# Attention: scores masked into a negated minimum, the output bank emptied first in its step, the residual sum on GpSimd

### What is the reference?

```python
def _L1_ffn_ref(x, ln_w, ff_ln_w, wq, wk, wv, wo, wg, w1, w3, w2):
    ...
    h = _rms(x, ln_w)
    q = (h @ wq).reshape(B, S, NHEADS, HEAD_DIM)
    ...
# second layer, at the end of reference():
x = x + _L1_ffn_ref(_layernorm(x, axis=-1), L1_ffn_ln_w, ...)
```

### What was edited?

VectorE's masked reduction now scales the masked scores by -1/8 and keeps the minimum, so that its result is the bias itself; the separate multiply and its semaphore are gone, and the exponential takes scale -1. The add of xd to X is gone from front. In post only X2 = xd + bank 2 is left, and post is called at the start of step 3, ahead of masked; the mean square stays where post stood. X + X2 is one add on GpSimd in step 3, and the store of X to the stream waits for it.

```diff
@@ -441,7 +440,7 @@
                              X[:, 4 * s:4 * s + 4, :]).then_inc(acc_in[0], 16)
 
             def stream_out1(b):
-                sp.wait_ge(wo_taken, b + 1)
+                sp.wait_ge(x_sum, b + 1)
                 sp.dma_start(acc[1][0][ds(b * P, P), :], X[:, ds(b, 1), :].rearrange("p b l -> p (b l)"))\
                     .then_inc(acc_in[1], 16)
 
@@ -708,11 +707,18 @@
                             pattern=[[-1, P]], channel_multiplier=1).then_inc(consts, 1)
             root(3)
 
+            def x_plus_x2(b):
+
+                pool.wait_ge(wo_taken, b + 1)
+                xb = X[:, ds(b, 1), :].rearrange("p b l -> p (b l)")
+                g.tensor_tensor(xb, xb, X2[:], ALU.add).then_inc(x_sum, 1)
+
             def body(b):
                 for i in range(4):
                     if i == 2 and there(b - 2):
                         scatter(1, b - 2, 1, POS1, HR1, scattered1, (0, 1))
                     if i == 3 and there(b - 1):
+                        x_plus_x2(b - 1)
                         root1(b - 1)
                     if i == 0 and there(b + 1):
                         rope(b + 1, 0)
@@ -813,10 +819,10 @@
 
             def exps(b, i):
                 for par in range(2):
-                    act.wait_ge(nb_ready, b * 8 + (2 * i + par + 1))
+                    act.wait_ge(sm_taken, b * 8 + (2 * i + par + 1))
                     for q in range(4):
                         s = SM[i % 2][par][:, q, :]
-                        ins = a.activation(s, s, ACT.Exp, bias=nbias[i % 2][:, par, q:q + 1], scale=HD ** -0.5,
+                        ins = a.activation(s, s, ACT.Exp, bias=nbias[i % 2][:, par, q:q + 1], scale=-1.0,
                                            accum_out=rs[i % 2][:, par, q:q + 1])
                     ins.then_inc(ex_ready, 1)
 
@@ -1583,7 +1589,6 @@
                 need(dve, side_full, turned_h)
                 v.scalar_tensor_tensor(out=Hd, in0=xd, scalar=RMS[:, ds(b, 1)], in1=lnw_s, op0=ALU.mult, op1=ALU.mult)\
                     .then_inc(h_ready[1], 1)
-                v.tensor_tensor(xb, xb, xd, ALU.add).then_inc(f_res, 1)
 
             def rope(p, n):
                 dve.wait_ge(proj_full, p * 6 + (n + 1 if n < 4 else 6))
@@ -1613,12 +1618,11 @@
                     dve.wait_ge(s_full, b * 8 + (2 * i + par + 1))
                     settle(dve, dve_settled)
                     for q in range(4):
+
                         ins = v.tensor_tensor_reduce(SM[i % 2][par][:, q, :], PS[:, par, q * P:(q + 1) * P], maskneg,
-                                                     1.0, -3e38, ALU.add, ALU.max, mx[i % 2][:, par, q:q + 1])
+                                                     -(HD ** -0.5), 3e38, ALU.add, ALU.min,
+                                                     nbias[i % 2][:, par, q:q + 1])
                     ins.then_inc(sm_taken, 1)
-                    dve.wait_ge(sm_taken, b * 8 + (2 * i + par + 1))
-                    v.tensor_scalar(nbias[i % 2][:, par, :], mx[i % 2][:, par, :], -(HD ** -0.5), None, ALU.mult)\
-                        .then_inc(nb_ready, 1)
 
             def p_t(b, i):
                 dve.wait_ge(td_full, turned(b, 2 * i + 2))
@@ -1632,11 +1636,12 @@
             def post(b):
 
                 dve.wait_ge(wo_full, b + 1)
-                dve.wait_ge(f_res, b + 1)
-                xb = X[:, ds(b, 1), :].rearrange("p b l -> p (b l)")
+                need(dve, x_sum, b)
                 xd = XD[:, ds(b % 4, 1), :].rearrange("p b l -> p (b l)")
-                v.tensor_tensor(xb, xb, PS[:, 2, 0:D], ALU.add)
                 v.tensor_tensor(X2[:], xd, PS[:, 2, 0:D], ALU.add).then_inc(wo_taken, 1)
+
+            def mean_square(b):
+
                 dve.wait_ge(wo_taken, b + 1)
                 settle(dve, dve_settled)
 
@@ -1665,6 +1670,8 @@
                 for i in range(4):
                     prev = b if i else b - 1
                     coming = b + 1 if i else b
+                    if i == 3 and there(b - 1):
+                        post(b - 1)
                     if there(b):
                         masked(b, i)
                     if there(coming):
@@ -1673,7 +1680,7 @@
                         dve.wait_ge(side_taken, side(b, 4))
                         places(1, 1, RB[1]["RS"].rearrange("p b e -> p (b e)"), b - 2, HR1, POS1)
                     if i == 3 and there(b - 1):
-                        post(b - 1)
+                        mean_square(b - 1)
                     if i == 0 and there(b + 1):
                         rope(b + 1, 0)
                     if there(b + 1):
```

More of the change, by code:

```diff
@@ L228, in program @@
         OT = carve(SCR, o, 16, P); o += 16 * P
-        mx = [carve(SCR, o + 8 * i, 2, 4) for i in range(2)]; o += 16
         nbias = [carve(SCR, o + 8 * i, 2, 4) for i in range(2)]; o += 16
@@ L308, in program @@
         td_full, td_taken = sem("turned_full_for_dve"), sem("turned_taken_by_dve")
-        s_full, sm_taken, nb_ready, ex_ready = sem("s_full"), sem("s_masked"), sem("nbias_ready"), sem("exp_ready")
+        s_full, sm_taken, ex_ready = sem("s_full"), sem("s_masked"), sem("exp_ready")
         ri_ready, p_ready = sem("rinv_ready"), sem("p_normalized")
@@ L313, in program @@
         wo_full, wo_taken = sem("wo_full"), sem("wo_taken")
-        f_res, row_feat = sem("xd_added"), sem("row_features_ready")
+        x_sum, row_feat = sem("x2_added"), sem("row_features_ready")
         out_done = sem("out_done")
```

### Where does the old version spend its time?

The page is one execution under the profiler, slowest core; times in us unless marked ns, Lnnn a source line. Parts: engine busy times, 40 slices in busy tenths (PEclk is TensorE's granted clock), DMA queues, the critical chain, the costliest instruction groups (busy, mean ns, idle before and its releaser), DMA issues.

```text
span 1425.0 us, 25213 instructions
## 1 busy us (share of the span) xinstructions
PE 1214.4 (85%) x5472; PEld 739.4 (52%) x5473; DVE 864.4 (61%) x3028; ACT 513.9 (36%) x1765; POOL 676.5 (47%) x551
## 2 busy tenths in 40 slices
PE   4996996999289847999999999999999639999992
PEld 2443563666144424566666665566666415555551
DVE  6988443344558847787777777777777323333332
ACT  3000220333110004655555555555556213333331
POOL 5772242455357433455545554555554314545451
PEclk9998888999779969999999999999999759999996
DMA  8346125566844120000000000000000444555557
GB/s 271 109 133 199 47 78 136 86 101 99 226 138 125 46 68 1 5 17 13 18 19 19 19 16 15 19 19 19 19 20 21 157 94 77 87 88 87 89 86 207
DMA packets 100484, 110.27 MB, mean 77 GB/s; under 512 B 9313, under 2 KB 96225, under 8 KB 100193
## 3 DMA queue, kind: packets, MB, share of 16 engines
q1 hardware_dynamic: 77792, 79.54, 18.6%
q0 software_dynamic: 21216, 28.93, 12.5%
q10 hardware_dynamic: 1440, 1.40, 0.5%
HBM read 65.69 MB, written 48.34 MB: 80 GB/s over the span
## 4 chain that ended last, share of the span: by engine, by line
PE 76%; DVE 9%; issue 5%; DMA 4%; ACT 2%; SPq 2%; POOL 1%; DVEq 0%; POOLq 0%; ACTq 0%
PE PS L1073 14%; PE PS L1134 11%; PE PS L940 8%; PE PS L1190 7%; PE PS L1109 7%; PE PS L1167 4%; PE PS L939 4%; PE PS L1157 3%; PE PS L1179 3%; PE PS L1040 3%; PE PS L1143 2%; DVE SCR L1616 2%; PE PS L1065 2%; PE PS L1082 2%; PE PS L1028 2%
## 5 line engine op out<-in xcount | busy, mean ns | idle before, releaser
L654 POOL DMA_INDIRECT stream<-SCR,row_tokens x114 | 176.9, 1552 | 207.9 <-ACT SCR L806 169.6
L1134 PE MATMUL PS<-WREG,SCR 128*128 128x512 f32 x384 | 196.2, 639 | 29.6 <-DVE X L1639 29.0
L1073 PE MATMUL PS<-WREG,SCR 128*128 x472 | 207.6, 562 | 8.9 <-issue 4.7
L819 ACT ACTIVATE SCR<-SCR 128x128 f32<-128x128 f32 x512 | 198.1, 392 | 21.2 <-DVE SCR L1620 21.0
L637 POOL DMA_INDIRECT rows_by_expert<-SCR,POS x96 | 95.1, 990 | 144.8 <-DVE POS L1426 111.2
L693 POOL TENSOR_TENSOR SCR<-SCR 128x512 f32<-128x512 f32 x128 | 136.3, 1086 | 45.2 <-DVE SCR L1630 45.2
L1549 DVE COPY SCR<-PS 128x256 f32<-128x256 f32 (+1 forms) x116 | 49.1, 423 | 177.2 <-PE PS L1082 177.2
L685 POOL TENSOR_TENSOR SCR<-SCR 128x512 f32<-128x512 f32 x64 | 81.4, 1272 | 114.2 <-DVE SCR L1601 113.9
L1616 DVE CUSTOM_DVE_ANT_0 SCR<-PS,SCR 128x128 f32<-128x128 f32 x512 | 117.6, 283 | 14.4 <-PE PS L1157 13.9
L1073 PEld LDWEIGHTS PS<-WREG,SCR 128*128 128x128 f32 x472 | 81.0, 191 | 82.2 <-issue 65.4
L1134 PEld LDWEIGHTS PS<-WREG,SCR 128*128 128x128 f32 x384 | 69.9, 202 | 94.8 <-issue 53.3
(11 more groups left out here) (185 smaller groups left out, 2158.6 us busy)
## 6 DMA issues: line engine op xcount, KB each, us to landing
SCR<-rows_by_expert SPq DMA_DIRECT2D x120, 136.5 KB, 2.1
WREG<-in_w SPq DMA_DIRECT2D x32, 256.0 KB, 3.0
WREG<-in_gu SPq DMA_DIRECT2D x16, 352.0 KB
stream<-zrow SPq DMA_DIRECT2D x2, 2176.0 KB, 12.3
WOR<-toeplitz SPq DMA_DIRECT2D x32, 128.0 KB, 2.1
X<-stream SPq DMA_DIRECT2D x8, 512.0 KB, 7.1
SCR<-stream SPq DMA_DIRECT2D x8, 512.0 KB, 8.0
WREG<-in_w SPq DMA_DIRECT2D x2, 2048.0 KB, 11.2
```

What stands on the lines that cost most here:

```text
L654: g.indirect_dma_start(out=acc[n][u][:, :], out_offset=bass.IndirectOffsetOnAxis(ap=ids[u][:], axis=0), in_=yt[u], in_offset=None, compute ...
L819: ins = a.activation(s, s, ACT.Exp, bias=nbias[i % 2][:, par, q:q + 1], scale=HD ** -0.5, accum_out=rs[i % 2][:, par, q:q + 1])
L1073: ins = mm(PS[:, 2 + u, 0:2 * inter], xTt[u][:, k, :], up[:, k, ds(e, 1), :].rearrange("p e j -> p (e j)"), start=(k == 0), stop=(k == 1))
L1134: ins = mm(PS[:, 2 if c in (0, 4) else 3, :], hT[:, k, :], w[:, k, :], start=(k == 0), stop=(k == 1))
```

### What were the times without the change?

| | |
|---|---|
| median of 3 runs | 1421.59 us (1420.95 to 1427.4) |
| profiled execution | 1426.6 us, span 1425.0 us |
| TensorE busy | 1214.4 us, 85% of the span |
| VectorE busy | 864.4 us, 61% |
| ScalarE busy | 513.9 us, 36% |
| GpSimd busy | 676.5 us, 47% |
| masked scores (L1616, DVE) | 512 instructions, 283 ns mean |
| query, key and value projections (L1134, PE) | 196.2 us busy, 29.6 us idle ahead of them |

### Faster or slower?

Run time went down by 3.5%.

The changed kernel takes 1373.8 us (median of 4 runs, 1369.73 to 1376.62) against 1422.43 us before, a ratio of 0.9651 with a 95% interval of 0.9621 to 0.9682: 48.6 us less. The profiled execution took 1372.48 us, its span is 1370.9 us.

The account below looks back on a forecast made before the run. The prediction took TensorE to set the attention loop's pace. From 1421.6 us it took off 28.6 us of waiting and 12 us of clock, less 3 us for new waits, 38 us in all: 1384 us, between 1373 and 1398 us.

Parts of the forecast that it names:

- TensorE sets the pace of the loop, its one wait is for the output bank, and the change takes it away whole: Attention loop: TensorE's only sizeable wait is the query projection's, for VectorE to empty the output bank; nearly all should go.
- The wait gives back 28.6 us: Query projection in the attention loop: TensorE waits for the output bank 13 times, 28.6 us in all, nearly all regained.
- The lower clock behind the wait gives back 12 of an estimated 14 us: TensorE in the loop: granted clock of 0.98, 0.98 and 0.95 loses an estimated 14 us; some 12 us come back.
- 3 us are lost again to new short waits: Attention loop: 3 us set against the gain, as VectorE and GpSimd have less time for rotation and normalization each step.
- The sum, 28.6 + 12 - 3 = 38 us: Whole kernel: idle time plus clock less new short waits gives 38 us, from 1421.6 to 1384 us.
- Order and lighter VectorE work as one remedy: VectorE: without the X add and ahead of masking, the freeing add empties the bank 1.7 us before TensorE asks.
- GpSimd's extra add is free: GpSimd gains one 256-wide add a batch, beside work that no row shows on TensorE's path.
- The other side: Masked reduction's minimum form takes twice 0.28 us, holding VectorE 2.2 us more each step: near 1440 us; slower overall, chance 0.03.

### Why the prediction found the cause and fell short of the gain

The main cause of the measured gain is that TensorE no longer waits for VectorE to empty the output bank in step 3 of the attention loop, and no longer runs at a lower clock behind most of those waits. Before, it waited about 2.15 us in each of 13 sequences; a sequence here is the time from one output projection to the next. After, it is busy for 99.77 of 100 us at a granted clock of 1.00, and a sequence takes 33.52 us instead of 35.94 or 37.52 us. Five idle additions on VectorE, ahead of the add that frees the bank, put a wait of 2.54 us back in the changed kernel; with nothing else changed but the order of that add and the masking, they brought it to 1430.55 us, above the 1422.43 us of the kernel before.

- *TensorE sets the pace of the loop, its one wait is for the output bank, and the change takes it away whole.* Right. The add that frees the bank ended 1.7 us before TensorE came for it, as forecast.
- *The wait gives back 28.6 us.* The idle time went as forecast, but it was not the whole price. A wait costs its length and a restart: in five kernels with waits of 0.71 to 2.54 us a sequence at the full clock was 33.78 to 33.80 us plus the wait, against 33.52 us without one. That is 0.28 us, 13 times, 3.6 us that the idle time of the profile does not hold and that the forecast put at nothing.
- *The lower clock behind the wait gives back 12 of an estimated 14 us.* The mechanism was right and the estimate better than what was taken of it. Nine of twelve sequences before were some 1.6 us longer, 14.4 us in all, and all of it came back: the granted clock in the loop is 1.00 now. The Trainium skill, TensorE: Matmul & The Clock Gate, Part 1, names 1.2 GHz and 2.4 GHz as this clock's two states. The traces agree: with four idle additions in the changed kernel, the same eight transposes took 1.71 us behind one wait and 0.87 us behind another.
- *3 us are lost again to new short waits.* None came: from 580 to 1010 us TensorE now waits for nothing. The 3 us were an allowance without a row behind it.
- *The sum, 28.6 + 12 - 3 = 38 us.* This is the step that failed: each of its three terms was too low. Of the 46.6 us by which the loop of the profiled execution became shorter, 28.6 are the idle time, 3.6 the restart and 14.4 the clock, and nothing goes off; the sum is 9 us short, by the restart left out (3.6), the deduction (3) and the clock's share (2.4). The two profiled executions lie 54.1 us apart, of which 3.5 us stand ahead of the loop and 4.0 us behind it. The part ahead tells nothing of the change: the first projection started at 512.9 us in the changed kernel and at 515.9 and 519.3 us in the same kernel with four and five idle additions, which come only behind it. What the 4.0 us behind are, and how the 46.6 us of one pair of executions go with the 48.6 us of the medians, stays open.
- *Order and lighter VectorE work as one remedy.* The prediction did not part them, and the runs did. With the bank emptied ahead of the masking and nothing else changed, the kernel took 1395.56 us: the scores are then masked later, so ScalarE reached its copy of the probabilities late and TensorE idled 0.65 us at the multiplication by V. With the residual sum moved to GpSimd alone it took 1388.16 us; with the masked minimum alone, in place of the maximum and the multiply, 1403.53 us. With everything but the order it took 1373.19 us, as good as the whole change. Moving the sum shortened the wait by 1.44 us and the minimum by 0.59 us, which together are 2.03 of the 2.15 us.
- *GpSimd's extra add is free.* Right: 0.74 us a sequence, and no wait of TensorE ends at it.
- *The other side: the minimum form of the masked reduction takes twice as long, 1440 us.* It did not happen; the reduction takes 284 ns as a minimum against 283 ns as a maximum.

The predicted 1384 us was 10 us too high. Its range began at 1373 us, at the very edge of the measured 1373.8 us; and the 1421.59 us from which it was counted, times the measured ratio of 0.9651, are 1372.0 us, just below that range.

### What carries over to other kernels?

When the engine that sets the pace waits once a loop, price the wait from the loop's period in kernels or sequences with and without it: its idle time was a lower bound here, to which restart and clock were added. Then compare how far ahead of the need the buffer would be freed with each part of a change alone; two parts may each be nearly enough, and reordering alone moves the delay to whoever was pushed back. A deduction for trouble that no row shows is as much a guess as a bonus would be.

### What did the runs show of the hardware?

- The same short wait is not always followed by the same clock. Of twelve sequences, a wait of 2.08 us (four idle additions) was followed by a lower clock in two, 2.15 us (the kernel before, with one wait of 2.93 us among them) in nine, 2.54 us (five idle additions) in nine, and 1.56 us (the kernel before with the masked minimum alone) in none, in one profiled execution each. In the kernel before with the residual sum on GpSimd alone none of the twelve, among them one wait of 2.34 us, was followed by it. Half a microsecond more of delay (2.08 to 2.54 us of wait) cost 21.6 us in the median, of which the delay itself is 13 x 0.46 = 6 us and seven more sequences with the lower clock some 11 us; the other 4 us were not traced. Why some sequences are spared was not found out.
- Eight VectorE reductions of 0.28 us start every 0.21 us, so that a 0.17 us multiply behind four of them cost 0.24 us of VectorE's time.
